# Preparing the first expert group inside the attention's steps 44 to 60, in a fused attention and mixture-of-experts kernel

## The chip, the cores and the metric

The kernel runs on one core of one Trainium2 chip. The metric is device time in microseconds (us) for one execution; the median of three runs of the kernel before is 740.07 us. One further execution was profiled, and all rows below are from it.

## The reference

64 batches of 128 tokens with 128 channels go through gated cross-attention (16 heads of 8 channels, 77 keys) and then through a gated mixture of 32 experts, of which each token uses 4.

```python
x = x + jnp.tanh(g_xattn[0]) * _L0_xattn_ref(_layernorm(x, axis=-1), ctx_1024, ctx_1024, fside, mask, ...)
x = x + jnp.tanh(g_ffn[0]) * _L0_ffn_ref(_layernorm(x, axis=-1), expert_sel, keys, values)
# attention: softmax(q k / sqrt(8) + mask) * group_prob, times v, times wo
# experts, xt of shape (8192, 128):
sel_logits = jnp.einsum('nd,ed->ne', xt, expert_sel)
gates = jax.nn.sigmoid(sel_logits)
sel_val, sel_idx = jax.lax.top_k(gates, N_HEADS)          # N_HEADS = 4
gate_full = jnp.zeros_like(gates).at[jnp.arange(N)[:, None], sel_idx].set(sel_val)
scores = jax.nn.relu(jnp.einsum('nd,edf->nef', xt, keys)) * gate_full[:, :, None]
out = jnp.einsum('nef,efv->nv', scores, values)
```

## The kernel before

The kernel is written engine by engine. Each engine has its own instruction stream in a fixed order, and semaphores (`wait_ge`, `then_inc`) tie the streams together. Nothing reorders instructions, so an instruction that waits holds everything behind it on its engine.

**The attention** runs as 64 steps, one batch each, software-pipelined: in step t TensorE (PE) makes the logits of batch t (L363 to L375, four PSUM banks 0 to 3), the transposed weights of batch t-1 (`turn_d` L409, `turn_p` L418), the head outputs of batch t-2 (`heads`, L439) and the output product of batch t-3 (L456, into the first quarter of PSUM bank 5, `bank_p`). `turn_p` overwrites all of bank 5 in the same step. ScalarE (ACT) does the exponentials (L626 in two halves, L670), copies out of PSUM (L633, L644, L647, L653, L657) and the first layernorm (L639). VectorE (DVE) takes row maxima (L874, L891), sums (L866), `wT` (L898), the shifted logits (L905) and writes the residual `x1` into `x_all` (L886). GpSimd (POOL) makes the weighted probabilities (`wmain` L1132, `wrem` L1139), the block form of the keys `kblk` (L1153), the 16-bit mask (L1157) and, in parts over the steps, the fp16 halves of the expert weights (`split_part`, L1171 to L1175). Steps 32 to 59 are a hardware loop of four steps; 60 to 66 are written out (63 is the last with logits, 64 to 66 drain).

**SyncE (SP)** issues all steady transfers in one queue. `reload(k)` sends, each after its own wait, the mask of batch k+2, its `prob_g`, the context of batch k+4 and `probT` of batch k+2; POOL's `kblk` for a batch waits for its mask. After `reload(61)` SP runs `spread(0, 0)`: when ACT has put the gates of expert group 0 into `gates_all`, it stores them to DRAM, waits for that store, and then broadcasts them back in eight cuts of two transfers each of 256 KB (`gates_wide`, L320).

**The experts** run as 16 groups of four batches (512 tokens), each 16 blocks of 128 hidden channels. A block is three PE products up (L525 to L527, into one of four banks), DVE's `hidden` (relu times `gates_wide`, L1018), ACT's high half (L701), POOL's low half (L1183), and four blocks later three PE products down (L541 to L543). Before a group can start it must be prepared: `normed` (ACT, four layernorms, L676), `turn_x` (PE, L483), `copy_x` (ACT, L683), `low_x` (DVE, L960), `select` (PE, twelve small products, L496 to L498), `gate_exp` (ACT, L689), the gate chain on DVE (`gates` L970 and L972 to `gates_kept` L1009), `turn_g` (PE, L504) and `copy_g` (ACT, L695). For group i+1 this runs inside `body(i)`. For group 0 there is no body before it; the kernel before does it at the end of steps 61 to 66:

```python
                if t == B - 3:
                    act.wait_ge(x1_ready, 2 * TILES)
                    normed(0)
                if t == B - 1:
                    copy_x(0, 0)
                if t == B:
                    ...
                    gate_exp(0)
                    normed(1)
                if t == B + 2:
                    copy_g(0)
```

## Time and profile before

| | |
|---|---|
| median of 3 runs | 740.07 us (738.74 to 741.19) |
| profiled execution, its own time | 741.89 us |
| its span, first to last instruction | 740.1 us |
| mean granted TensorE clock | 0.978 of full |
| busy: PE, ACT, DVE, POOL | 702.7, 539.8, 599.4, 585.9 us |
| attention, up to the first block of group 0 | 0 to 368 us |
| experts | 368 to 740 us |

The four busy times are sums over two phases with different limits, so they don't tell what the transition between the phases costs; for that the trace is read between 335 and 385 us. A matmul's end in the records is modelled and overlaps the next one's start, so lengths on PE are taken from start to start. The same holds for ACT and DVE, whose records also overlap a little.

### The profile page before, as it was taken

What the parts mean: (1) busy time and instruction counts of PE and PEld (TensorE: products, weight loads), DVE (VectorE), ACT (ScalarE), POOL (GpSimd) and SP (SyncE); (2) the same over time, 40 slices, a digit from 0 to 9 for tenths busy, and PEclk for the clock granted to TensorE, in tenths of its full rate; (3) what the DMA queues carried; (4) which work ended last, traced back from release to release, by engine and by line L of the source; (5) the groups of instructions that cost most, each with busy time, mean ns of one, the idle gap of its engine ahead of it and who ended that gap; (6) DMA issues with size and microseconds to landing.
All of it is one profiled execution on the core that took longest, in us unless ns stands there. A gap on an engine that the chain in (4) does not pass through costs nothing.

```text
span 740.1 us, 22331 instructions
## 1 busy us (share of the span) xinstructions
PE 702.7 (95%) x5988; PEld 429.1 (58%) x5988; DVE 599.4 (81%) x1546; ACT 539.8 (73%) x1930; POOL 585.9 (79%) x873
## 2 busy tenths in 40 slices
PE   6898999998999999999669998999999999999997
PEld 4566777776677777776424443444444444444443
DVE  6999999998899999999658897766677766677753
ACT  5798999999899999999536544555555565555553
POOL 2668988889988888887648877878878888888885
PEclk9999999999999999999969999999999999999999
DMA  9422222222222222222087878888889988889983
GB/s 347 153 62 53 69 69 65 72 60 68 60 65 67 66 64 72 63 67 56 3 208 184 187 180 196 200 193 203 202 201 226 213 201 193 201 201 217 231 195 89
DMA packets 69680, 102.17 MB, mean 138 GB/s; under 512 B 16896, under 2 KB 52096, under 8 KB 69120
## 3 DMA queue, kind: packets, MB, share of 16 engines
q1 hardware_dynamic: 68624, 96.99, 54.2%
q10 hardware_dynamic: 1008, 4.59, 1.5%
q8 instruction: 23, 0.38, 0.2%
q14 instruction: 25, 0.20, 0.1%
HBM read 96.31 MB, written 5.24 MB: 137 GB/s over the span
## 4 chain that ended last, share of the span: by engine, by line
PE 71%; ACT 12%; DVE 6%; issue 5%; POOL 3%; DMA 2%; ACTq 0%; POOLq 0%; DVEq 0%; SPq 0%
PE ps L525 7%; PE ps L526 7%; PE ps L527 7%; PE ps L541 7%; PE ps L543 7%; PE ps L542 7%; ACT soft L626 6%; PE ps L439 4%; PE ps L363 3%; PE ps L418 3%; PE ps L396 3%; PE ps L409 3%; PE ps L375 3%; DMA mask_in<-in_mask 2%; ACT xn L639 1%
## 5 line engine op out<-in xcount | busy, mean ns | idle before, releaser
L1183 POOL TENSOR_TENSOR hid_lo<-hid,hid_hi 128x512 f16<-128x512 f32 x256 | 293.1, 1159 | 76.0 <-ACT hid_hi L701 64.2
L701 ACT CAST hid_hi<-hid 128x512 f16<-128x512 f32 x256 | 156.6, 617 | 164.0 <-DVE hid L1018 163.8
L1018 DVE SCALAR_TENSOR_TENSOR hid<-ps,gates_wide 128x512 f32<-128x512 f32 x256 | 175.8, 688 | 103.6 <-PE ps L527 69.3
L626 ACT ACTIVATE soft<-ps,negmax 128x77 f32<-128x77 f32 x512 | 171.3, 421 | 11.2 <-DVE negmax L874 11.0
L626 ACT ACTIVATION_READ_ACCUMULATOR soft<-ps,negmax 128x1 f32 x512 | 145.9, 302 | 0.0
L1132 POOL TENSOR_TENSOR wmain<-soft,prob_g 128x512 f32<-128x512 f32 x64 | 76.0, 1187 | 48.1 <-ACT soft L626 48.1
L525 PE MATMUL ps<-x_hi,keys_hi 128*128 128x512 f16 x256 | 98.9, 386 | 0.0
L526 PE MATMUL ps<-x_lo,keys_hi 128*128 128x512 f16 x256 | 98.7, 385 | 0.0
L527 PE MATMUL ps<-x_hi,keys_lo 128*128 128x512 f16 x256 | 98.5, 385 | 0.0
L541 PE MATMUL ps<-hid_hi,values_hi 128*128 128x512 f16 x256 | 97.5, 381 | 0.7 <-ACT hid_hi L701 0.4
L542 PE MATMUL ps<-hid_hi,values_lo 128*128 128x512 f16 x256 | 97.5, 381 | 0.0
L543 PE MATMUL ps<-hid_lo,values_hi 128*128 128x512 f16 x256 | 97.5, 381 | 0.0
L874 DVE TENSOR_REDUCE negmax<-ps 128x4 f32<-128x308 f32 x128 | 55.2, 472 | 10.8 <-PE ps L375 10.1
L1153 POOL TENSOR_TENSOR kblk<-kT,w 128x308 f32<-128x308 f32 x64 | 45.1, 705 | 19.2 <-ACT kT L644 10.3
L363 PE MATMUL ps<-kblk,qT 32*128 32x308 f32 x512 | 53.1, 484 | 2.3 <-ACT qT L647 1.6
L905 DVE TENSOR_TENSOR soft<-ps,negmax 128x308 f32<-128x308 f32 x128 | 54.6, 467 | 0.0
L891 DVE TENSOR_REDUCE negmax<-ps 128x4 f32<-128x308 f32 x128 | 54.3, 465 | 0.0
L866 DVE TENSOR_REDUCE sums<-soft 128x8 f32<-128x616 f32 x64 | 50.2, 785 | 4.8 <-ACT soft L670 0.9
L670 ACT ACTIVATE soft<-soft 128x616 f32<-128x616 f32 x64 | 49.7, 776 | 0.2 <-DVE soft L905 0.2
L1139 POOL TENSOR_TENSOR wrem<-soft,prob_g 128x104 f32<-128x104 f32 x128 | 47.8, 395 | 0.0
L541 PEld LDWEIGHTS ps<-hid_hi,values_hi 128*128 128x128 f16 x256 | 25.1, 98 | 32.2 <-issue 1.5
L527 PEld LDWEIGHTS ps<-x_hi,keys_lo 128*128 128x128 f16 x256 | 25.4, 99 | 31.5 <-issue 2.2
(156 smaller groups left out, 1553.4 us busy)
## 6 DMA issues: line engine op xcount, KB each, us to landing
gates_wide<-gates_dram SPq DMA_DIRECT2D x256, 256.0 KB, 7.6
mask_in<-in_mask SPq DMA_DIRECT2D x64, 128.0 KB, 2.1
ctxT<-in_ctx SPq DMA_DIRECT2D x64, 102.5 KB, 2.0
...
```

The costliest lines, as they stand in the source:

```text
L363: pe.matmul(ps[:, bank_lg[r], 0:4 * KEYS], qT[rows, p, :], kblk[rows, p].rearrange("p a b -> p (a b)"), start=True, stop=False)
L525: pe.matmul(o, keys_hi[:, w], x2_hi[:, p, :], start=True, stop=False)
L526: pe.matmul(o, keys_hi[:, w], x2_lo[:, p, :], start=False, stop=False)
L527: pe.matmul(o, keys_lo[:, w], x2_hi[:, p, :], start=False, stop=True).then_inc(u_done, 1)
L541: pe.matmul(o, values_hi[:, w], hid_hi[:, s, :], start=(f == 0), stop=False)
L542: pe.matmul(o, values_lo[:, w], hid_hi[:, s, :], start=False, stop=False)
L543: pe.matmul(o, values_hi[:, w], hid_lo[:, s, :], start=False, stop=(f == BLOCKS - 1)).then_inc(down_done, 1)
L626: v = act.activation(soft[:, p, h * KEYS:(h + 1) * KEYS], ps[:, bank_lg[r], (h - 4 * r) * KEYS:(h - 4 * r + 1) * KEYS], ACT.Exp, bias=negm ...
L701: act.copy(hid_hi[:, f % RING, :], hid[:, f % LAG, :]).then_inc(hhi_ready, 1)
L1018: dve.scalar_tensor_tensor(hid[:, f % LAG, :], ps[:, bank_u[f % UP], :], 0.0, gates_wide[:, f, :], ALU.max, ALU.mult).then_inc(hid_ready, 1)
L1132: pool.tensor_tensor(wmain[:].rearrange("p c (e k) -> p c e k", e=2), pairs(0)[:, :, KREM:KREM + P].rearrange("p c (e k) -> p c e k", e=2) ...
L1183: pool.tensor_tensor(hid_lo[:, f % RING, :], hid[:, f % LAG, :], hid_hi[:, f % RING, :], ALU.subtract).then_inc(hlo_ready, 1)
```

## The change

Group 0 is prepared from step 44 on. The hardware loop now ends at step 43 and steps 44 to 63 are written out. ACT does one layernorm of group 0 at the end of each of the steps 44 to 47; PE turns them in steps 48 and 49 (two each) into the upper half of bank 5, beside the output product, and reads must be over before `turn_p` writes the bank; `select` is in step 50, the gate chain in steps 51 to 57 (its scores in `hid`, in SBUF), `turn_g` and `copy_g` in step 58. Group 1's layernorms are in steps 52 to 55. SP stores group 0's gates after `reload(59)` and puts the first two cuts of `gates_wide` ahead of `reload(60)` and `reload(61)`. The first two up blocks run in step 64, the third in 65, the fourth in 66. In `body(0)` the gate chain of group 1 is two blocks later. The last two weight blocks are split by POOL in steps 49 to 55.

```diff
 SHARE = 5
+LAST = 44
+NORMED, TURNED, SELECTED, GATED, OUT = LAST, LAST + 4, LAST + 6, LAST + 7, LAST + 14
...
-        bank_sg, bank_xy, bank_u, bank_y = 2, 1, (3, 0, 5, 4), (6, 7)
+        bank_sg, bank_xy, bank_u, bank_y = 2, 1, (3, 0, 4, 5), (6, 7)
...
         sel_done, egate_ready, gate_steps = sem("sel_done"), sem("egate_ready"), sem("gate_steps")
         gt_done = sem("gt_done")
 
@@ -236,8 +239,9 @@
             peeled(-3, FILL * UNROLL)
             looped(FILL, MID, early)
             peeled(MID * UNROLL, (MID + 1) * UNROLL)
-            looped(MID + 1, B // UNROLL - 1, late)
-            peeled(B - UNROLL, B + 3)
+            looped(MID + 1, LAST // UNROLL, late)
+            peeled(LAST, B)
+            return lambda t: peeled(t, t + 1)
...
-            for k in range(B - UNROLL, B - 2):
-                reload(k, k % 2, k % RING4, with_ctx=False)
...
-            def spread(i, p, and_store=False):
+            def keep(i, p):
 
                 sp.wait_ge(gates_copied, i + 1)
                 sp.dma_start(gates_dram[p].rearrange("e j n -> j e n"),
                              gates_all[:]).then_inc(gates_stored, 16)
                 sp.wait_ge(gates_stored, (i + 1) * 16)
+
+            def widen(i, p, c):
+
                 by_half = gates_dram[p].rearrange("(h f) j n -> h (f j n)", h=2)
+                cut = slice(c * CUT, (c + 1) * CUT)
+                after(sp, hid_ready, (i - 1) * BLOCKS + (c + 1) * CUT)
+                for h in range(2):
+                    src = by_half[h:h + 1, c * CUT * GT:(c + 1) * CUT * GT].broadcast_to([FE, CUT * GT])
+                    sp.dma_start(gates_wide[h * FE:(h + 1) * FE, cut, :].rearrange("p f n -> p (f n)"),
+                                 src).then_inc(wide_in[c], 16)
...
+            def spread(i, p, and_store=False):
+
+                keep(i, p)
...
+                    widen(i, p, c)
...
-            spread(0, 0)
+            keep(0, 0)
+            for k in range(B - UNROLL, B - 2):
+                widen(0, 0, k - B + UNROLL)
+                reload(k, k % 2, k % RING4, with_ctx=False)
+            for c in range(2, BLOCKS // CUT):
+                widen(0, 0, c)
...
+                    first_group_read(u + 1)
...
+                    first_group(t)
...
+                if isinstance(t, int) and t == B:
+                    up(0, 0, 0)
+                    up(0, 1, 0)
                 if batch(t - 1):
                     turn_p(t - 1)
...
+            def first_group(t):
+
+                if not isinstance(t, int):
+                    return
+                if t in (TURNED, TURNED + 1):
+                    pe.wait_ge(x2_ready, 1)
+                    for j in range(2):
+                        last = pe.transpose(ps[:, bank_p, (2 + j) * P:(3 + j) * P], x2[:, 2 * (t - TURNED) + j, :], ident[:])
+                    last.then_inc(xt_first if t == TURNED else xt_done, 1)
+                if t == SELECTED:
+                    pe.wait_ge(sel_split, 2)
+                    select(0, 0)
+                if t == OUT:
+                    turn_g(0)
+
+            def first_group_read(t):
+
+                if isinstance(t, int) and t == TURNED:
+                    pe.wait_ge(xlo_first, 1)
+                if isinstance(t, int) and t == TURNED + 1:
+                    pe.wait_ge(xlo_ready, 1)
+                if isinstance(t, int) and t == SELECTED:
+                    pe.wait_ge(egate_ready, 1)
+                if isinstance(t, int) and t == OUT:
+                    pe.wait_ge(gates_copied, 1)
...
@@ -512,13 +558,12 @@
                     pe.wait_ge(xlo_ready, 1)
                     pe.wait_ge(shifted, B)
                     pe.wait_ge(exp_done[0], B)
+                    pe.wait_ge(keys_split, 2 * BLOCKS)
+                if isinstance(i, int) and i == 0 and f == 2:
+                    pe.wait_ge(d_copied, B)
+                if isinstance(i, int) and i == 0 and f == 3:
                     pe.wait_ge(p_copied, B)
-                    pe.wait_ge(d_copied, B)
-                    pe.wait_ge(keys_split, 2 * (BLOCKS - 2))
-                if isinstance(i, int) and i == 0 and f == 2:
                     pe.wait_ge(x1_ready, B)
-                if isinstance(i, int) and i == 0 and f == BLOCKS - 2:
-                    pe.wait_ge(keys_split, 2 * BLOCKS)
                 after(pe, hid_ready, n - UP + 1)
                 w = slice(f * P, (f + 1) * P)
...
-                for f in range(BLOCKS):
+                for f in range(LAG if isinstance(i, int) and i == 0 else 0, BLOCKS):
...
             def extra(t):
 
-                if t == B - 1:
-                    turn_x(0)
-                if t == B:
-                    select(0, 0)
-                if t == B + 2:
-                    turn_g(0)
-
-            steps(pe, step, extra)
+                pass
+
+            run = steps(pe, step, extra)
+            run(B)
+            turn_x(1)
+            run(B + 1)
+            up(0, 2, 0)
+            run(B + 2)
+            up(0, 3, 0)
+            select(1, 1)
...
+                first_group(t)
...
+            def first_group(t):
+
+                if not isinstance(t, int):
+                    return
+                if t in (TURNED, TURNED + 1):
+                    half = slice((t - TURNED) * 2 * P, (t - TURNED + 1) * 2 * P)
+                    act.wait_ge(xt_first if t == TURNED else xt_done, 1)
+                    act.wait_ge(x1_ready, t - 2)
+                    act.copy(x2_hi[:, 0, half], ps[:, bank_p, 2 * P:4 * P]).then_inc(xhi_first if t == TURNED else xhi_ready, 1)
+                if t == SELECTED:
+                    act.wait_ge(unscale_ready, 2)
+                    act.wait_ge(yscale_ready, 2)
+                    act.wait_ge(x1_ready, t - 2)
+                    gate_exp(0)
+                if t == OUT:
+                    act.wait_ge(x1_ready, t - 2)
+                    copy_g(0)
...
+                if t == NORMED:
                     act.wait_ge(x1_ready, 2 * TILES)
-                    normed(0)
-                if t == B - 1:
-                    copy_x(0, 0)
-                if t == B:
-                    act.wait_ge(unscale_ready, 2)
-                    act.wait_ge(yscale_ready, 2)
-                    gate_exp(0)
-                    normed(1)
-                if t == B + 2:
-                    copy_g(0)
-
-            steps(act, step, extra)
-            act.wait_ge(x1_ready, B)
+                if NORMED <= t < NORMED + TILES:
+                    v = normal(0, t - NORMED)
+                    if t == NORMED + TILES - 1:
+                        v.then_inc(x2_ready, 1)
+                if t == SELECTED + 2:
+                    act.wait_ge(xt_done, 1)
+                if SELECTED + 2 <= t < SELECTED + 2 + TILES:
+                    v = normal(1, t - SELECTED - 2)
+                    if t == SELECTED + 1 + TILES:
+                        v.then_inc(x2_ready, 1)
+
+            run = steps(act, step, extra)
+            run(B)
+            run(B + 1)
+            copy_x(1, 1)
+            for f in range(LAG):
+                high(0, f)
+            gate_exp(1)
...
+                if isinstance(t, int) and t in (TURNED, TURNED + 1):
+                    half = slice((t - TURNED) * 2 * P, (t - TURNED + 1) * 2 * P)
+                    dve.wait_ge(xhi_first if t == TURNED else xhi_ready, 1)
+                    dve.tensor_tensor(x2_lo[:, 0, half], ps[:, bank_p, 2 * P:4 * P], x2_hi[:, 0, half],
+                                      ALU.subtract).then_inc(xlo_first if t == TURNED else xlo_ready, 1)
...
+                        later = 2 if isinstance(i, int) and i == 0 else 0
                         if f == 0:
                             low_x(i + 1, 1 - p)
-                        if f == 2:
+                        if f == 2 + later:
                             gates(i + 1)
-                        if f == 3:
+                        if f == 3 + later:
                             gates_top(i + 1)
-                        if f == 4:
+                        if f == 4 + later:
                             gates_against(i + 1)
-                        if f == 5:
+                        if f == 5 + later // 2:
                             gates_more(i + 1)
-                        if f == 6:
+                        if f == 6 + later // 2:
                             gates_rank(i + 1)
-                        if f == 7:
+                        if f == 7 + later // 2:
                             gates_kept(i + 1)
...
-                if t == B - 1:
-                    low_x(0, 0)
-                if t == B:
+                if t == GATED:
                     gates(0)
+                if t == GATED + 2:
                     gates_top(0)
+                if t == GATED + 3:
                     gates_against(0)
-                if t == B + 1:
+                if t == GATED + 4:
                     gates_more(0)
+                if t == GATED + 5:
                     gates_rank(0)
+                if t == GATED + 6:
...
-            steps(dve, step, extra, early=early_stats)
+            run = steps(dve, step, extra, early=early_stats)
+            run(B)
+            hidden(0, 0)
+            hidden(0, 1)
+            run(B + 1)
+            low_x(1, 1)
+            hidden(0, 2)
+            run(B + 2)
+            hidden(0, 3)
...
-                if B <= t < B + 2:
-                    split_block(BLOCKS - 2 + t - B)
+                if TURNED <= t < TURNED + 2 * UNROLL and t % 2 == 1:
+                    i = BLOCKS - 2 + (t - TURNED) // UNROLL
+                    for part in range(t % UNROLL - 1, t % UNROLL + 1):
+                        split_part(i, slice(i * P, (i + 1) * P), part, scaled_late, scaled_end, BLOCKS - 2)
```

**SP's queue after its loop.** `probT` in the first row is the last transfer of the loop's last step, `reload(59)`; `gates_dram` is the store of the gates. Before:

```order
L271 DMA probT<-in_fsideT 128x128
L263 DMA mask_in<-in_mask 128x256
L267 DMA prob_g<-in_fside 128x77
L271 DMA probT<-in_fsideT 128x128
L263 DMA mask_in<-in_mask 128x256
L267 DMA prob_g<-in_fside 128x77
L271 DMA probT<-in_fsideT 128x128
L311 DMA gates_dram<-gates_all 4x32x128
L320 DMA gates_wide<-gates_dram 64x1024 x16
```

In the changed kernel:

```order
L275 DMA probT<-in_fsideT 128x128
L312 DMA gates_dram<-gates_all 4x32x128
L323 DMA gates_wide<-gates_dram 64x1024 x2
L267 DMA mask_in<-in_mask 128x256
L271 DMA prob_g<-in_fside 128x77
L275 DMA probT<-in_fsideT 128x128
L323 DMA gates_wide<-gates_dram 64x1024 x2
L267 DMA mask_in<-in_mask 128x256
L271 DMA prob_g<-in_fside 128x77
L275 DMA probT<-in_fsideT 128x128
L323 DMA gates_wide<-gates_dram 64x1024 x12
```

The mask of batch 62 stood right behind the loop; it is now third, behind the store (whose completion SP waits for) and two 256 KB transfers, and the mask of batch 63 is behind two more.

**PE in step 64, from the last row of its `heads` on** (wmain is `turn_p`, x is `turn_x` of group 1, keys_hi and keys_lo belong to an up block). Before:

```order
L439 MATMUL ps<-wT,vmain 32x128 x8
L418 MATMUL ps<-w,wmain 128x128 x4
L471 MATMUL ps<-w,wrem 128x128 x2
L473 MATMUL ps<-w,rexp 128x128
L496 MATMUL ps<-sel_hi,x_hi 128x32
L497 MATMUL ps<-sel_lo,x_hi 128x32
L498 MATMUL ps<-sel_hi,x_lo 128x32
L496 MATMUL ps<-sel_hi,x_hi 128x32
```

In the changed kernel:

```order
L454 MATMUL ps<-wT,vmain 32x128 x8
L570 MATMUL ps<-x_hi,keys_hi 128x512
L571 MATMUL ps<-x_lo,keys_hi 128x512
L572 MATMUL ps<-x_hi,keys_lo 128x512
L570 MATMUL ps<-x_hi,keys_hi 128x512
L571 MATMUL ps<-x_lo,keys_hi 128x512
L572 MATMUL ps<-x_hi,keys_lo 128x512
L433 MATMUL ps<-w,wmain 128x128 x4
L490 MATMUL ps<-w,wrem 128x128 x2
L492 MATMUL ps<-w,rexp 128x128
L528 MATMUL ps<-w,x 128x128 x4
L472 MATMUL ps<-wo_g,oT 128x128
```

Where the select products of group 0 followed the step, there are now two up blocks ahead of its `turn_p`, and `turn_x` of group 1 behind it. The third up block stands in the same way ahead of the last output product (oT), the fourth behind it.

**DVE at the end of the changed kernel's step 56**, from `oT` on (hid holds the scores, rank is `rank2`); before, the row behind `oT` was `sums`:

```order
L1001 TENSOR_TENSOR oT<-ps,ct 128x128
L1086 TENSOR_TENSOR rank<-hid,n_above 128x128
L1090 SCALAR_TENSOR_TENSOR hid<-rank,hid 128x128
L942 TENSOR_REDUCE sums<-soft 128x8
L950 TENSOR_REDUCE negmax<-ps 128x4 x2
```

Two operations of the gate chain (in steps 51 to 57 between one and four of them) now stand between the end of a step and the sums and maxima of the next one.

## Rows read from the trace of the kernel before

**Rows 1.** Busy time by stretch; PEclk is the granted TensorE clock.
```profile
320.00:330.00 10.00, 10.00 (x128) 7.44 (x127) 9.34 (x26) 10.00 (x49) 8.35 (x17) 1.00 0.28 66
...
374.00:376.00 2.00, 0.00 (x0) 0.00 (x0) 0.00 (x0) 0.00 (x0) 0.00 (x0) 0.50 1.04 240
```

**Rows 2.** ACT in order of time, steps 60 to 64.
```profile
340.06 0.79 ACT L670 ACTIVATE soft<-soft 128x616 f32<-128x616 f32 x1
...
345.20 0.72 ACT L670 ACTIVATE soft<-soft 128x616 f32<-128x616 f32 x1
345.83 1.63 ACT L676 ACTIVATE x<-x_all,offset_all,rstd_all 128x128 f32<-128x128 f32 x4
347.37 0.56 ACT L633 COPY wT<-ps 128x512 f32<-128x512 f32 x1
...
351.33 0.77 ACT L670 ACTIVATE soft<-soft 128x616 f32<-128x616 f32 x1
...
362.03 0.34 ACT L689 ACTIVATE ps<-ps,neg_unscale_sel 128x128 f32<-128x128 f32 x1 [2.40 <-PE ps L498]
```

**Rows 3.** DVE in order of time, steps 60 and 61, then group 0's gate chain.
```profile
340.47 0.28 DVE L920 TENSOR_TENSOR oT<-ps,ct 128x128 f32<-128x128 f32 x1
340.88 0.79 DVE L866 TENSOR_REDUCE sums<-soft 128x8 f32<-128x616 f32 x1
341.87 0.86 DVE L874 TENSOR_REDUCE negmax<-ps 128x4 f32<-128x308 f32 x2 [0.19 <-PE ps L375]
...
362.74 0.97 DVE L972 RECIPROCAL ps<-ps 128x128 f32<-128x128 f32 x1
...
366.07 0.27 DVE L988 TENSOR_REDUCE n_above<-above 128x4 f32<-128x128 f32 x1
...
367.92 0.27 DVE L886 TENSOR_TENSOR x_all<-ps,xb 128x128 f32<-128x128 f32 x1
```

**Rows 4.** SP's transfers in order of time; then landing times of `gates_wide` transfers.
```profile
339.96 0.34 SPq L263 DMA_DIRECT2D mask_in<-in_mask  x1
...
368.94 0.68 SPq L311 DMA_DIRECT2D gates_dram<-gates_all  x1
371.49 10.09 SPq L320 DMA_DIRECT2D gates_wide<-gates_dram  x16
...
DMA to landing us min/median/max: 3.5/7.1/10.7
```

**Rows 5.** Landing times of the masks; POOL's `kblk` of batch 62.
```profile
DMA to landing us min/median/max: 2.2/2.3/2.9
...
342.58 0.71 POOL L1153 TENSOR_TENSOR kblk<-kT,w 128x308 f32<-128x308 f32 x1
```

**Rows 6.** PE in order of time, steps 62 to 64 and group 0; last a stall in group 2.
```profile
345.68 0.80 PE L363 MATMUL ps<-kblk,qT 32*128 32x308 f32 x8
...
351.75 0.80 PE L363 MATMUL ps<-kblk,qT 32*128 32x308 f32 x8
...
355.81 0.38 PE L471 MATMUL ps<-w,wrem 128*128 128x128 f32 x2
...
358.21 0.46 PE L456 MATMUL ps<-wo_g,oT 128*128 128x128 f32 x2 [1.26 <-ACT wT L633]
...
364.54 0.46 PE L456 MATMUL ps<-wo_g,oT 128*128 128x128 f32 x2 [2.63 <-ACT wT L633]
...
384.58 0.38 PE L525 MATMUL ps<-x_hi,keys_hi 128*128 128x512 f16 x1
...
385.23 0.38 PE L541 MATMUL ps<-hid_hi,values_hi 128*128 128x512 f16 x1
...
448.37 0.20 PE L496 MATMUL ps<-sel_hi,x_hi 128*128 128x32 f16 x1 [2.85 <-DVE x_lo L960]
```

**Rows 7.** DVE's first `hidden` of group 0, and the stretch behind group 2's stall.
```profile
376.23 0.69 DVE L1018 SCALAR_TENSOR_TENSOR hid<-ps,gates_wide 128x512 f32<-128x512 f32 x1 [8.04 <-DMA gates_wide<-gates_dram]
...
450.00:452.00 2.00, 2.00 (x7) 0.74 (x6) 1.70 (x3) 0.62 (x1) 1.04 (x2) 0.55 1.02 219
```

70 lines of the change are left out of this document (39 added, 31 removed).

## The prediction

> **What bounds the kernel now.** I read the busy time by stretch first. In the middle of the attention PE and ACT are both busy 10.00 of 10 us, and DVE 9.34 [rows 1]. ACT's own rows say which of the two sets the pace: its `L670` follows itself after 5.14 us (340.06, 345.20), and when four extra layernorms of 1.54 us are put into its stream (345.83 to 347.37), the next interval is 6.13 us [rows 2]. The extra work shows up almost whole, so in a step ACT has nothing to spare; PE needs a little under 5.0 us and waits the rest. DVE has a gap of only 0.19 us before its maxima [rows 3]. So three engines are within some 0.3 us of the step's length, and whatever is added to ACT costs its length, while DVE hides 0.2 to 0.3 us per step.
>
> The second view is PE in order of time after step 60 [rows 6]. Waits appear: 1.26 us and 2.63 us for ACT, whose `wT` copy stands behind group 0's preparation. Then DVE's first `hidden` of group 0 starts at 376.23 after 8.04 us of waiting for `gates_wide` [rows 7]: the gates were stored only at 368.94 and the broadcasts issued from 371.49 on [rows 4]. In this hole PE is at half clock (0.50 at 374 to 376, [rows 1]), that is 1.2 instead of 2.4 GHz, and it stays so for the first blocks. At 384.58 the seventh up block of group 0 starts and from there on an up or down block takes 0.65 us (to 385.23) [rows 6]. From the logits of batch 62 (345.68) to that block the kernel before takes 38.90 us. This stretch is what the change can shorten; before it, the change only adds. The experts behind it are bound by PE and are not edited, except that group 1's gate chain in `body(0)` is later.
>
> **What it adds to steps 44 to 58.** On ACT: eight layernorms at 1.54 us per four are 3.1 us [rows 2]. Two half copies of `x_hi` in steps 48 and 49: ACT's part lies between a 128x128 operation (0.3) and a 128x512 copy (0.5), and DVE's subtraction behind it stands ahead of the shifted logits that ACT's last exponential waits for; I take 0.35 us each, 0.7 together. `gate_exp` 0.3 us (by its row, 0.34 less the overlap) and `copy_g` 0.25 [rows 2]. On DVE: the reciprocal of 128x128 takes 0.97 us [rows 3], with the addition ahead of it 1.3 us, placed at 340.75 of a step, where `sums` would start at 340.88 and the maxima have 0.19 us to spare [rows 3]: 0.95 us in step 51. The row is a reciprocal in PSUM and the new one is in SBUF; half and once its length bound it (0.5 to 1.1). The six small operations from `n_above` to `gsel` take 1.85 us (366.07 to 367.92, [rows 3]), in three pairs. The first pair lies beside a layernorm that delays ACT by 0.39 us anyway; the other two cost 0.6 less 0.3, so 0.6 us together. `gates_top` and `gates_against` lie beside layernorms too and cost nothing; without that cover they would cost 0.2 us each. PE's transposes, `select` and `turn_g` are under 0.3 us in any step and PE has that much. POOL gets 1.2 us in four steps, and it idles 0.7 to 1.0 us in each step with its results needed over 1 us after they are ready; I take nothing (up to 0.3 each if that is wrong). Sum: 3.1 + 0.7 + 0.55 + 0.95 + 0.6 = **5.9 us** (range 5.0 to 7.5). That the steps are written out instead of looped I cost at nothing: steps 60 and 61, written out, follow in 5.14 us as well.
>
> **What SP's new order does.** In the kernel before, the mask of batch 62 is issued at 339.96 [rows 4] and lands 2.2 to 2.9 us later, just ahead of `kblk` at 342.58 [rows 5]. Now the store of the gates is issued in its place. By the rows the store takes 2.55 us until SP goes on (368.94 to 371.49) and a broadcast 0.63 us to issue (16 in 10.09) [rows 4]. So, on the clock of the kernel before, the two broadcasts go out at 342.5 and 343.1 and the mask at 343.8. The bounds for its landing: 2.2 us, if the broadcasts don't hold it up (346.0), and 10.7 us, the longest landing of a broadcast in a queue of sixteen (354.5) [rows 4, 5]. The first pair before landed by 376.23, that is 4.7 us after the first issue [rows 7]; at 240 GB/s [rows 1] the mask's 128 KB are another 0.5 us. I take 342.5 + 4.7 + 0.5 = 347.7. `kblk` takes 0.7 us, PE's logits of batch 62 start at 348.4 instead of 345.68: a new **wait of 2.7 us** (1.0 to 9.5). Behind `kblk` on POOL stand the mask's conversion, `xb` and `wmain`; PE needs them at its `turn_p`, 3.5 us after the logits, so they follow with 0.2 us. The mask of batch 63 is behind two more broadcasts, but everything has slipped by 2.7 us when POOL wants it, and I count no second wait.
>
> The Trainium skill says in DMA: Bandwidth & Descriptors, section Queues, rings and completion order, that each of the DMA engines consumes its descriptors in ring order; that speaks against putting a small urgent transfer behind 512 KB in one queue, and by it the wait is 2.7 us; without it the sum would be 1.7 us lower. The rows agree with it as far as they go: landings grow from 3.5 to 10.7 us within a train of sixteen.
>
> **The end of the attention and group 0's first blocks, now.** PE's work from the logits of batch 62 on: steps 62 and 63 at 4.4 us each (351.75 to 355.81, and 0.33 of transposes) 8.8; step 64 3.2 (358.21 to 362.03 less `select` and its way to ACT); step 65's output product and heads 1.0 (inside 364.54 to 366.07); step 66 0.2; four up blocks 2.6, `turn_x(1)` 0.45, `select(1)` 0.3, and two up and two down blocks until the seventh up block starts, 2.6 [rows 3, 6]. Together 19.2 us at full clock. Waits: 2.7 for the mask; 0.2 for POOL; 1.0 in step 64, where PE still waits for ACT's copy of `turn_p(62)`, which stands behind the exponentials of step 63 (1.26 before [rows 6]); 0.2 in step 65; 0.9 ahead of the fourth up block, which waits for the last `x1` on DVE, behind `low_x(1)` and a `hidden` of 0.6 us each. Sum 5.0. The broadcasts are no wait any more: the twelve left go out right after step 62 and are issued in 7.5 us, before the fourth `hidden`. Then the later gate chain of group 1: two pieces per block beside the token statistics from block 8 on make DVE's `gsel` about 0.7 us late for `turn_g(1)`: 0.7. And the clock: both a wait of 2.63 us and one of 2.85 us before were followed by half clock; behind the latter the granted clock was 0.57 for 4 us [rows 6, 7], which costs 4 x 0.43 = 1.7 us of PE's work; part of that is hidden in waits for ACT in step 63, I take 1.5. Total 19.2 + 5.0 + 0.7 + 1.5 = 26.4 us instead of 38.90: **12.5 us less**.
>
> **Sum.** 12.5 - 5.9 = 6.6 us. Against the profiled execution's own 741.89 us (span 740.1) that is 735.3; it was 1.8 us above the median, and against the median 740.07 us it gives **733.5 us**.
>
> **Rivals.**
> 1. The mask isn't held up by the broadcasts (wait of 1.0 us). For it: transfers run on many engines at once and landings scatter. Then PE doesn't idle long enough for the clock to fall: 1.7 + 1.5 us less, 730.3.
> 2. The steps 44 to 58 cost more than their parts: three engines are near the step's length and a DVE wait for ACT in mid-step pushes both; 7.5 instead of 5.9. With a second clock fall in steps 64 to 66, where PE waits 1.0 and 0.9 us, another 1.5. 736.6. For it is that three engines have little slack; against, that four layernorms cost 1.0 us more in one interval, not 2.
> 3. The other side: the mask lands like a late broadcast. It decides at a wait of 2.7 + 6.6 = 9.3 us, after which the kernel isn't faster; at the bound of 9.5 us, with a clock stretch as long as before's behind it, 742. Against it: only two broadcasts stand ahead, not fifteen.
> 4. The change doesn't do what it says: the first blocks wait for `gates_wide` or for the weights all the same. Against: the store is issued over 15 us ahead of the first `hidden`. If half of the 8.04 us came back, 737.5.
>
> Apart from these, the wait of 2.85 us in group 2 [rows 6] comes from DVE work that isn't edited, but it can come out shorter or longer by 1 to 2 us.
>
> **How the numbers follow.** What a measurement of this kernel can tell from no change is 0.3%, 2.2 us, so faster is below 737.9 us. Forecast (731.8 to 735.5): 0.50. Rival 1 (729 to 731.8): 0.20. Rival 2 (735.5 to 737.9): 0.17. Rival 4, 0.05, of which half is within 2.2 us. Rival 3, 0.08, half within, half slower. Faster 0.89, same 0.07, slower 0.04. The range from 729.0 to 737.5 takes in the forecast, most of rivals 1 and 2, and leaves out under 2 in 10.
>
> **What would show it in the changed profile.** ACT's intervals of `L670`'s successor at 5.5 us in steps 44 to 47 and 52 to 55, about 6.1 in step 51; the two at 5.5 in 48 and 49. SP: about 3.8 us between the last looped `probT` and the mask. POOL waiting some 5 us for the mask of batch 62, PE 2.7 us for `kblk`. No wait of DVE for `gates_wide`. No half clock in group 0's blocks, but a short stretch in step 62 or 63. From the logits of batch 62 to the seventh up block 26.4 us. I would be wrong above all if the mask came much earlier or later, or if the clock stayed low for long behind that wait.

## The result and the profile after

The changed kernel takes 737.05 us (median of 9 runs, 735.99 to 738.44), the kernel before beside it 740.07 us (9 runs, 738.74 to 742.71): ratio 0.9957, 95% interval 0.9941 to 0.9972. That is 3.0 us faster, where 6.6 us were forecast (733.5 us). The median lies inside the stated range of 729.0 to 737.5, near its upper end. The profiled executions, 741.89 and 737.05 us (spans 740.1 and 735.1), differ by 4.8 us.

Line numbers in rows of after are its own. ACT: `L671` exponentials, `L716` the last one of a step (`L626`, `L670` before), `L678` the `wT` copy, `L726` the half copy, `L738` a layernorm. PE: `L377` logits, `L433` `turn_p`, `L472` output product, `L541` `select`, `L570` the first product of an up block. DVE: `L979` the half `x_lo`, `L1055` to `L1099` the gate chain in the order of before's `L970` to `L1009`. POOL: `L1233` `wmain`, `L1254` `kblk`.

**The steps that carry the preparation.** The distance from one `L716` to the next is the length of a step. Three such rows of after, around the step in which `gates(0)` runs (start, duration; before, such a step takes 5.15 us):

```profile
291.98 0.80 ACT L716 ACTIVATE soft<-soft 128x616 f32<-128x616 f32 x1
...
297.20 0.73 ACT L716 ACTIVATE soft<-soft 128x616 f32<-128x616 f32 x1
...
303.91 0.72 ACT L716 ACTIVATE soft<-soft 128x616 f32<-128x616 f32 x1
```

So from step 50 to 51 it is 5.22 us, and from 51 to 52 it is 6.71. All distances, worked out in the same way (the first column is the step whose last exponential opens the interval):

| interval | what is added | after minus 5.15 us, each | forecast |
|---|---|---|---|
| 44 to 46 | a layernorm each | 0.32, 0.30, 0.31 | 0.39 each |
| 47, 48 | layernorm and half copy; half copy | 1.13, 0.42 | 0.39 + 0.35, 0.35 |
| 49, 50 | `select`, `gate_exp` | 0.19, 0.07 | 0.3 together |
| 51 | `gates(0)`: addition, reciprocal | 1.56 | 0.95 |
| 52, 53 | layernorms, `gates_top` | 0.32, 0.29 | 0.39 each |
| 54, 55 | layernorms, `gates_against`, `n_above` and scan | 0.59, 0.56 | 0.39 each |
| 56, 57 | `rank` pair; `kept` pair, `turn_g`, `copy_g` | 0.63, 0.67 | 0.85 together |
| 58 to 60 | nothing | -0.08, 0.06, 0.01 | 0 |
| sum | | 7.35 | 5.9 |

**VectorE's gate operations.** DVE in steps 51 to 57 of after: first what stands before and behind `gates(0)`, then of each later piece its own rows.

```profile
297.62 0.28 DVE L1001 TENSOR_TENSOR oT<-ps,ct 128x128 f32<-128x128 f32 x1
297.81 1.03 DVE L1055 TENSOR_SCALAR hid<-hid 128x128 f32<-128x128 f32 x1
298.88 0.95 DVE L1057 RECIPROCAL hid<-hid 128x128 f32<-128x128 f32 x1
...
315.14 0.28 DVE L1070 TENSOR_TENSOR above<-hid,best 128x128 f32<-128x128 f32 x1
315.34 1.27 DVE L1071 TENSOR_TENSOR hid<-hid,best 128x128 f32<-128x128 f32 x1
...
321.18 0.27 DVE L1076 TENSOR_REDUCE n_above<-above 128x4 f32<-128x128 f32 x1
321.37 0.96 DVE L1080 TENSOR_TENSOR_SCAN hid<-late,hid 128x128 f32<-128x128 f32 x1
...
326.88 0.82 DVE L1086 TENSOR_TENSOR rank<-hid,n_above 128x128 f32<-128x128 f32 x1
...
332.67 0.82 DVE L1095 TENSOR_TENSOR kept<-hid,above 128x128 f32<-128x128 f32 x1
```

And POOL's product `wmain` in the same steps:

```profile
297.58 1.18 POOL L1233 TENSOR_TENSOR wmain<-soft,prob_g 128x512 f32<-128x512 f32 x1
...
315.18 1.29 POOL L1233 TENSOR_TENSOR wmain<-soft,prob_g 128x512 f32<-128x512 f32 x1 [1.04 <-ACT soft L671]
...
320.87 1.19 POOL L1233 TENSOR_TENSOR wmain<-soft,prob_g 128x512 f32<-128x512 f32 x1
...
326.37 1.19 POOL L1233 TENSOR_TENSOR wmain<-soft,prob_g 128x512 f32<-128x512 f32 x1 [0.90 <-ACT soft L671]
...
332.15 1.19 POOL L1233 TENSOR_TENSOR wmain<-soft,prob_g 128x512 f32<-128x512 f32 x1 [1.53 <-ACT soft L671]
```

Five operations with 128x128 results are long: 1.03, 1.27, 0.96, 0.82 and 0.82 us, beside 0.28 for `above`, which has the same shape and two inputs in SBUF as well and started 0.04 us before `wmain` did (315.14 and 315.18). Each of the five ends 0.08 to 0.27 us behind the end of a `wmain` that began ahead of it: 298.84 and 298.76, 316.61 and 316.47, 322.33 and 322.06, 327.70 and 327.56, 333.49 and 333.34. So they look like operations that stand still until POOL's is over. Not every operation does: the reduction `n_above`, with one input in SBUF, took its 0.27 us in the middle of a `wmain` (321.18, inside 320.87 to 322.06). `sums`, the first operation of the next step, follows behind them in DVE's queue, so the next maxima and the exponentials are late too.

**The half copy.** DVE in step 48 of after, and the wait of PE for it:

```profile
279.84 0.42 DVE L979 TENSOR_TENSOR x_lo<-ps,x_hi 128x256 f16<-128x256 f32 x1 [0.45 <-ACT x_hi L726]
280.18 0.85 DVE L986 TENSOR_TENSOR soft<-ps,negmax 128x308 f32<-128x308 f32 x2
...
280.41 0.63 PE L433 MATMUL ps<-w,wmain 128*128 128x128 f32 x4 [0.47 <-DVE x_lo L979]
```

DVE idles 0.45 us for ACT's half copy, does 0.42 us of work, and only then come the shifted logits (280.18), which ACT's last exponential needs. PE waits 0.47 us.

**The end of the attention.** SP of after, from the last `probT` of the loop's kind on:

```profile
347.50 0.33 SPq L275 DMA_DIRECT2D probT<-in_fsideT  x1
348.04 0.68 SPq L312 DMA_DIRECT2D gates_dram<-gates_all  x1
350.92 1.14 SPq L323 DMA_DIRECT2D gates_wide<-gates_dram  x2
352.11 0.59 SPq L267 DMA_DIRECT2D mask_in<-in_mask  x1
```

The store takes 2.88 us until SP goes on, two broadcasts go out, and the mask of batch 62 is issued at 352.11. POOL's `kblk` of that batch and PE's logits behind it:

```profile
356.32 0.70 POOL L1254 TENSOR_TENSOR kblk<-kT,w 128x308 f32<-128x308 f32 x1 [5.59 <-DMA mask_in<-in_mask]
...
357.12 0.80 PE L377 MATMUL ps<-kblk,qT 32*128 32x308 f32 x8 [3.27 <-issue]
...
368.92 0.46 PE L472 MATMUL ps<-wo_g,oT 128*128 128x128 f32 x2 [1.21 <-ACT wT L678]
...
377.17 0.38 PE L570 MATMUL ps<-x_hi,keys_hi 128*128 128x512 f16 x1 [0.92 <-DVE x_all L962]
...
380.70 0.38 PE L570 MATMUL ps<-x_hi,keys_hi 128*128 128x512 f16 x1
...
386.31 0.33 PE L550 MATMUL ps<-w,gsel 128*128 128x128 f32 x1 [0.26 <-DVE gsel L1099]
```

POOL waits 5.59 us for the mask, PE 3.27 us for `kblk`: [rows 5, 6] had no such wait in step 62. Later PE waits 1.21 us for `wT`, 0.92 us for the last `x1`, and 0.26 us for `gsel` of group 1. The seventh up block, at 384.58 in [rows 6], starts at 380.70. DVE has no wait for `gates_wide` any more; the one of 8.04 us in [rows 7] is gone.

The granted clock (last but two of the columns: the stretch, its length, busy time of the five engines with their counts, PEclk, DMA share, GB/s) behind the wait, and around the wait that [rows 6] places in group 2. (By the code it stands at the start of group 3, ahead of `select` for group 4.)

```profile
358.00:359.00 1.00, 1.00 (x7) 0.95 (x6) 0.79 (x3) 0.20 (x1) 1.00 (x2) 0.60 0.17 43
359.00:361.00 2.00, 2.00 (x11) 1.37 (x9) 2.00 (x7) 2.00 (x14) 2.00 (x5) 0.50 0.00 0
...
362.00:364.00 2.00, 2.00 (x32) 1.30 (x25) 1.52 (x4) 1.34 (x4) 1.56 (x3) 1.00 0.58 145
...
450.00:452.00 2.00, 2.00 (x12) 1.05 (x11) 2.00 (x7) 1.72 (x3) 2.00 (x2) 1.00 1.07 240
440.00:470.00 30.00, 27.15 (x151) 13.01 (x151) 21.82 (x44) 16.34 (x31) 24.09 (x22) 1.00 0.87 202
...
444.99 0.19 PE L541 MATMUL ps<-sel_hi,x_hi 128*128 128x32 f16 x1 [2.85 <-DVE x_lo L1041]
```

After the wait of 3.27 us it falls to half (1.2 GHz) for some 3 us; step 62 takes PE 6.04 us (357.12 to 363.16) in place of 4.4, so the clock costs 1.6 us. After the other wait of 2.85 us (444.99), which is as long as before [rows 6], it stays at 1.00 in this execution, where [rows 7] has 0.55 in the kernel before.

### The profile page after: what moved, and what is told of

Same layout as the page of the kernel before. It is cut to its first block, busy times and chain, and to the rows that moved or that the text cites. A ratio compares the mean times of both kernels' runs of the same rounds, so it can differ in the third digit from the quotient of the medians.

```text
span 735.1 us, 22079 instructions
## 1 busy us (share of the span) xinstructions
PE 697.7 (95%) x5988; PEld 427.8 (58%) x5988; DVE 601.9 (82%) x1547; ACT 541.3 (74%) x1931; POOL 586.8 (80%) x873
## 3 DMA queue, kind: packets, MB, share of 16 engines
HBM read 96.31 MB, written 5.24 MB: 138 GB/s over the span
## 4 chain that ended last, share of the span: by engine, by line
PE 62%; ACT 15%; DVE 11%; issue 6%; POOL 2%; DMA 2%; ACTq 0%; POOLq 0%; DVEq 0%; SPq 0%
ACT soft L671 9%; PE ps L570 7%; PE ps L572 7%; PE ps L571 7%; PE ps L586 7%; PE ps L588 7%; PE ps L587 7%; PE ps L454 3%; PE ps L377 2%; PE ps L433 2%; ACT xn L684 2%; PE ps L410 2%; DMA mask_in<-in_mask 2%; PE ps L423 2%; PE ps L389 2%
## 5 line engine op out<-in xcount | busy, mean ns | idle before, releaser
L671 ACT ACTIVATE soft<-ps,negmax 128x77 f32<-128x77 f32 x512 | 171.8, 425 | 17.2 <-DVE negmax L950 17.1
L671 ACT ACTIVATION_READ_ACCUMULATOR soft<-ps,negmax 128x1 f32 x512 | 143.3, 304 | 0.0
L1233 POOL TENSOR_TENSOR wmain<-soft,prob_g 128x512 f32<-128x512 f32 x64 | 76.1, 1190 | 47.4 <-ACT soft L671 46.9
L570 PE MATMUL ps<-x_hi,keys_hi 128*128 128x512 f16 x256 | 97.0, 379 | 0.9 <-DVE x_all L962 0.9
L572 PE MATMUL ps<-x_hi,keys_lo 128*128 128x512 f16 x256 | 97.0, 379 | 0.0
L571 PE MATMUL ps<-x_lo,keys_hi 128*128 128x512 f16 x256 | 97.0, 379 | 0.0
L1254 POOL TENSOR_TENSOR kblk<-kT,w 128x308 f32<-128x308 f32 x64 | 45.2, 706 | 25.7 <-DMA mask_in<-in_mask 15.5
L377 PE MATMUL ps<-kblk,qT 32*128 32x308 f32 x512 | 51.9, 474 | 5.6 <-issue 3.5
L716 ACT ACTIVATE soft<-soft 128x616 f32<-128x616 f32 x64 | 50.2, 784 | 0.1
L678 ACT COPY wT<-ps 128x512 f32<-128x512 f32 x64 | 40.8, 637 | 7.1 <-PE ps L433 5.6
L423 PE MATMUL ps<-w,soft 128*128 128x128 f32 x256 | 40.7, 283 | 5.0 <-ACT qT L692 4.0
```

Of the source, the lines that this page charges most:

```text
L377: pe.matmul(ps[:, bank_lg[r], 0:4 * KEYS], qT[rows, p, :], kblk[rows, p].rearrange("p a b -> p (a b)"), start=True, stop=False)
L570: pe.matmul(o, keys_hi[:, w], x2_hi[:, p, :], start=True, stop=False)
L571: pe.matmul(o, keys_hi[:, w], x2_lo[:, p, :], start=False, stop=False)
L572: pe.matmul(o, keys_lo[:, w], x2_hi[:, p, :], start=False, stop=True).then_inc(u_done, 1)
L671: v = act.activation(soft[:, p, h * KEYS:(h + 1) * KEYS], ps[:, bank_lg[r], (h - 4 * r) * KEYS:(h - 4 * r + 1) * KEYS], ACT.Exp, bias=negm ...
L1233: pool.tensor_tensor(wmain[:].rearrange("p c (e k) -> p c e k", e=2), pairs(0)[:, :, KREM:KREM + P].rearrange("p c (e k) -> p c e k", e=2) ...
```

## The experiments

They were made on three chips; each ratio is to the kernel before, run on the same chip in turns (its medians were 742.16, 741.39 and 742.58 us). Theory at the start: the change gives 12 us at the group's start and pays 7.35 us for it in the steps; another 5 us are not had, because the mask waits behind the store and the broadcasts. Rival: the gates' placing is harmless and what was lost lies in the written-out steps, or in the up blocks that interrupt steps 64 to 66.

One marker is used in all of them: the distance from the start of the last exponential of step 41, ahead of everything that changed, to the start of the seventh up block of group 0. It is 142.38 us before (242.20 to 384.58) and 137.77 after (242.93 to 380.70), 4.6 less.

**Masks first.** SP reads the two masks back ahead of the store of the gates and all broadcasts:

```diff
-            keep(0, 0)
             for k in range(B - UNROLL, B - 2):
-                widen(0, 0, k - B + UNROLL)
                 reload(k, k % 2, k % RING4, with_ctx=False)
-            for c in range(2, BLOCKS // CUT):
+            keep(0, 0)
+            for c in range(BLOCKS // CUT):
                 widen(0, 0, c)
```

> The changed kernel with SP's old order: reload(60) and reload(61) first, then the store of group 0's gates and all sixteen broadcasts; everything else as changed. Theory (the masks stand behind the store and the broadcasts in one queue): POOL's 5.59 us wait for the mask of batch 62 goes back to under 1 us, PE's 3.27 us wait ahead of the logits of batch 62 is gone, and so is the half clock of some 3 us behind it, which made that step's PE work 1.6 us longer; 4.5 to 5 us less than the changed kernel, about 732.3. The broadcasts are still in time: the first hidden of group 0 comes over 10 us after reload(61). Rival (the time is only moved: the broadcasts, issued some 8 us later, are now late for the first blocks): DVE waits for gates_wide, and 0 to 2 us are left of it, 735 to 737.

Measured: 732.62 us (4 runs, 732.11 to 734.18), ratio 0.9874 (0.9852 to 0.9897). SP of this kernel, POOL's `kblk` of batch 62, the first row of PE in this stretch that has a wait, and the clock:

```profile
347.20 0.34 SPq L267 DMA_DIRECT2D mask_in<-in_mask  x1
...
357.32 0.68 SPq L312 DMA_DIRECT2D gates_dram<-gates_all  x1
359.84 6.27 SPq L323 DMA_DIRECT2D gates_wide<-gates_dram  x10
...
349.83 0.71 POOL L1253 TENSOR_TENSOR kblk<-kT,w 128x308 f32<-128x308 f32 x1
...
363.48 0.46 PE L471 MATMUL ps<-wo_g,oT 128*128 128x128 f32 x2 [1.30 <-ACT wT L677]
...
352.00:372.00 20.00, 17.64 (x214) 12.57 (x213) 16.73 (x45) 14.74 (x60) 13.15 (x24) 1.00 0.63 147
```

The mask goes out with nothing ahead of it, POOL and PE don't wait, and the clock stays at 1.00. The seventh up block starts at 375.26; from step 41 (242.31) on that is 132.95 us, 4.8 less than after, and the wait (3.27) and the clock (1.6) make 4.9. The broadcasts, now from 359.84 on, still come in time. So both prices of the mask are shown by taking them away.

Most of the mask's delay comes from its issue. After was 0.84 us behind this kernel at step 60 already (its last exponential at 348.15, here at 347.31); less that, the mask was issued 4.1 us later there (352.11 against 347.20), 2.9 us of it while SP waited for its store, and used 5.7 us later (356.32 against 349.83). The other 1.6 us lie between issue and use.

The Trainium skill says in DMA: Bandwidth & Descriptors, section Queues, rings and completion order, that each DMA engine works through its descriptors in ring order. By that rule the mask has to let the 512 KB ahead of it pass; the trace agrees: issued behind two broadcasts it was used 4.2 us later (352.11 to 356.32), with none ahead within 2.6 us (347.20 to 349.83). Broadcasts that only share the bandwidth with the mask would look the same here; no run tells the two apart.

**Gates in mid-step.** The same gate operations of group 0, called behind the shifted logits in DVE's step and not at its end:

```diff
                     v.then_inc(shifted, 1)
+                first_gates(t)
                 if batch(t - 1):
...
+            def first_gates(t):
+                if not isinstance(t, int):
+                    return
                 if t == GATED:
                     gates(0)
```

> The changed kernel with group 0's gate chain in the middle of DVE's steps 51 to 57, behind the shifted logits, instead of at their ends. Theory (DVE operations with two SBUF inputs, or a fast one-input one, wait for POOL's wmain, which starts at the step's end, since both use one SBUF port): the addition, the scan, rank and kept (1.03, 0.96, 0.82 and 0.82 us now) come down, rank and kept to about 0.3; steps 52 and 56 to 58 are 0.4 to 0.7 us shorter each, 1.5 to 2 us in all, about 735.3. Rival (the operations are longer because their operands are in SBUF, or DVE simply has no slack): the durations stay at 0.8 to 1.0 us wherever they stand, and the time stays at 737.

Measured: 736.18 us (5 runs, 734.41 to 736.75), ratio 0.9916 (0.9896 to 0.9935). DVE's gate operations of this kernel (one line lower here) and POOL's `wmain` of the first of these steps:

```profile
296.80 0.22 DVE L1056 TENSOR_SCALAR hid<-hid 128x128 f32<-128x128 f32 x1
297.05 0.95 DVE L1058 RECIPROCAL hid<-hid 128x128 f32<-128x128 f32 x1
...
297.29 1.19 POOL L1238 TENSOR_TENSOR wmain<-soft,prob_g 128x512 f32<-128x512 f32 x1
...
313.50 0.28 DVE L1072 TENSOR_TENSOR hid<-hid,best 128x128 f32<-128x128 f32 x1
...
319.03 0.41 DVE L1081 TENSOR_TENSOR_SCAN hid<-late,hid 128x128 f32<-128x128 f32 x1
...
324.38 0.28 DVE L1087 TENSOR_TENSOR rank<-hid,n_above 128x128 f32<-128x128 f32 x1
...
329.92 0.28 DVE L1096 TENSOR_TENSOR kept<-hid,above 128x128 f32<-128x128 f32 x1
```

The five long operations take 0.22, 0.28, 0.41, 0.28 and 0.28 us here, together 1.5 in place of 4.9. Their work and that of `wmain` are the same; what changed is which of the two comes first. The intervals 51 and 54 to 57 are 5.88, 5.45, 5.45, 5.41 and 5.24 us in place of 6.71, 5.74, 5.71, 5.78 and 5.82: 2.3 us less, and from step 41 (242.64) to the seventh up block (378.13) it is 135.49 us, 2.3 less than after as well. The move also takes the operations out from in front of `sums`; how much of the 2.3 us that alone would give, no run tells. The reciprocal keeps its 0.95 us, and interval 51 is still 0.73 us above 5.15. In the medians the gain isn't clear of noise: 736.18 us beside 736.82 for a kernel on the same chip (below, "Up blocks behind the steps") that has the gate operations where the changed kernel has them.

The Trainium skill's page SBUF — State Buffer, section SBUF: two separate sides, says that VectorE and GpSimd share a port pair as an exclusive lock: of a VectorE operation in a two-port mode, or with two SBUF inputs against a GpSimd operation that reads SBUF, and the GpSimd operation, whichever starts first has the pair for its whole instruction. The trace agrees with it: five operations were held up, one with two SBUF inputs that had begun first (315.14) was not, and neither was the one-input reduction (321.18). The six operations from `n_above` to `gsel`, 1.85 us in [rows 3], take 3.7 us in the changed kernel and 1.9 in this one.

**Only written out.** The kernel before, with steps 44 to 59 written out and nothing else changed:

```diff
-            looped(MID + 1, B // UNROLL - 1, late)
-            peeled(B - UNROLL, B + 3)
+            looped(MID + 1, 11, late)
+            peeled(44, B + 3)
```

> The kernel before with nothing but steps 44 to 59 written out instead of looped. Theory: it costs nothing; steps 44 to 59 stay at 5.15 us and the time is that of before within 0.3%. Rival (part of what the changed kernel loses in these steps is code loading): steps of 5.2 us or more, 1 us or more slower.

Measured: 742.59 us (12 runs), ratio 1.0000 (0.9986 to 1.0015). Its steps 44 to 57 take 5.15 to 5.17 us each. Writing steps out costs nothing, as the prediction took it.

**Up blocks behind the steps.** The changed kernel with its first four up blocks, and their `hidden`, behind step 66 in place of between steps 64 to 66:

```diff
-                if isinstance(t, int) and t == B:
-                    up(0, 0, 0)
-                    up(0, 1, 0)
...
-            up(0, 2, 0)
...
-            up(0, 3, 0)
+            for f in range(LAG):
+                up(0, f, 0)
```

> The changed kernel with group 0's first four up blocks behind step 66 instead of between the last steps; the preparation stays in steps 44 to 60. Theory (the blocks fill waits of PE in steps 65 and 66): 2.6 us of PE work go behind the chain heads, oT, output product, x1; PE waits there some 1.5 to 2 us more than now, so 738.5 to 739. Rival (the waits are the same length with or without the blocks, since DVE's hidden and low_x hold up the last x1): no difference to the changed kernel, 737, within 0.5 us.

Measured: 736.82 us (5 runs, 736.08 to 738.40), ratio 0.9927 (0.9909 to 0.9946); my theory was wrong. The waits of PE between 361 and 383 us:

```profile
369.04 0.46 PE L472 MATMUL ps<-wo_g,oT 128*128 128x128 f32 x2 [1.21 <-ACT wT L675]
...
374.55 0.49 PE L472 MATMUL ps<-wo_g,oT 128*128 128x128 f32 x2 [0.40 <-DVE oT L998]
```

The first four up blocks start at 374.87, 375.52, 376.17 and 376.82, the seventh at 380.41. From step 41 (242.70) that is 137.71 us, after's 137.77; from the logits of batch 62 (357.19) it is 23.2 us, beside 23.6 in after, behind a wait for the mask that is 0.3 us longer here (3.57). PE's waits here are 1.21 and 0.40 us, 1.6 together; with the blocks between the steps they are 1.21 and 0.92 in the rows of after above, 2.1 together. So the blocks fill no hole between steps 64 and 66: what they take there is missing at the steps, whose last product is then later. Behind the steps is no worse than between them, and by these rows 0.4 us better.

**The changed kernel again**, on another chip, beside the next three:

> The changed kernel itself, beside the others on one chip, for a second measurement of the whole change. All theories: 0.995 to 0.997 of the kernel before, some 3 us faster. The profile gives the rest: if the granted clock falls behind the stall of group 2's third batch (440 to 470 us) its span should stand about 1.5 us above the first profile's 735.1; if not, it should repeat it.

Measured: 737.38 us (10 runs, 735.95 to 738.65), ratio 0.9950 (0.9934 to 0.9966). In its profile (span 734.9) PE waits 2.71 us for `kblk`:

```profile
355.61 1.41 PE L377 MATMUL ps<-kblk,qT 32*128 32x308 f32 x8 [2.71 <-issue]
```

That is less than the 3.27 of the first profile, but the granted clock is low for longer (0.50 from 355 to 360 us, 0.54 from 360 to 362): step 62 takes PE 7.34 us (355.61 to 362.95), 2.9 us more than 4.4. Wait and clock are 5.6 us together here and 4.9 in the first profile. From step 41 (242.22) to the seventh up block (380.49) it is 138.27 us, 4.1 less than before.

**Both repairs.** Masks first and gates in mid-step in one kernel; the edits are the two above.

> The changed kernel with the masks read back first and group 0's gate operations moved into the middle of VectorE's steps 51 to 57. Theory (the two causes are separate: a wait of TensorE for kblk at the group's start, and VectorE waiting for GpSimd's wmain in steps 52 and 55 to 58): both gains add, 7 to 8 us of the masks and about 2 of the gates, so 0.984 to 0.986 of the kernel before, some 11 us faster than it and 8 to 9 faster than the changed kernel. Rival (the gate work moved into the middle only shifts the wait to a later place before the group starts, so one of the two gains vanishes in the sum): within 1 us of the masks alone, 0.987.

Measured: 731.19 us (5 runs, 730.94 to 731.27), ratio 0.9868 (0.9845 to 0.9892). It was run once more on a third chip:

> Masks and gates together once more, beside the other two on one chip: 730.9 to 731.5 us, as before.

Measured: 731.50 us (4 runs, 730.00 to 731.75), ratio 0.9858 (0.9840 to 0.9876). In the first of the two the seventh up block starts at 373.51, 130.98 us from step 41 (242.53): 6.8 us less than after, where the repairs gave 4.8 and 2.3 apart. So they add up to within 0.3 us. In time it is 6.2 us on one chip (737.38 to 731.19).

**The norms of group 2.** PE's wait of 2.85 us for `x_lo` is the same in every kernel so far. Just ahead of it DVE works through 21 small operations on the variances of rows 88 to 127 of the table of both layernorms (the second layernorm of batches 24 to 63), several of them 1.1 us long beside POOL's `hid_lo`. Two kernels spread them evenly over up blocks 8 to 15, once on top of both repairs and once on the kernel before; two others begin with them in block 0 and end in block 10. The edits, each against the order before:

```diff
-                    if isinstance(i, int) and i == 2:
+                    if isinstance(i, int) and i == 2 and f >= 8:
                         if f == 8:
                             dve.wait_ge(bn2_ready, B)
-                            variance(5)
-                        if f == 11:
-                            root_guess(5)
-                            root_better(5, 0)
...
+                        for _ in range((3, 3, 2, 3, 3, 3, 2, 2)[f - 8]):
+                            next(late_norm)()
```

```diff
-                    if isinstance(i, int) and i == 2:
-                        if f == 8:
+                    if isinstance(i, int) and i == 2 and f < 11:
+                        if f == 0:
                             dve.wait_ge(bn2_ready, B)
...
+                        for _ in range((3, 3, 1, 1, 1, 1, 1, 1, 3, 3, 3)[f]):
+                            next(late_norm)()
```

> The same as masks and gates together, and in group 2 the variances, roots and offsets of rows 88 to 127 are spread evenly over up blocks 8 to 15, two or three operations each, in place of 8 in block 8 and 5 or 6 in blocks 11, 12 and 13. Theory: TensorE's wait of 2.85 us for x_lo in the third batch of group 2 comes from VectorE being late after those heaps, and the clock that falls behind it costs up to 1.6 us more: 2.5 to 4.5 us less than masks and gates together, about 0.979 to 0.981 of the kernel before. Rival: VectorE's work in that stretch is the same in sum, so the wait only moves; within 0.5 us of masks and gates together.

> The kernel before with only that spread of the norm operations of group 2; nothing of the change. Theory: the wait for x_lo goes, and with it the fall of the clock behind it: 2.5 to 4.5 us faster than the kernel before (0.994 to 0.997) and less scatter between its runs. Rival: the wait moves and nothing is gained, 1.000.

Measured: 731.33 us (5 runs), ratio 0.9870 (0.9846 to 0.9893), and alone 741.65 us (12 runs), ratio 1.0003 (0.9988 to 1.0017): nothing gained. What PE and ACT wait for in the first of them:

```profile
437.10 0.20 PE L540 MATMUL ps<-sel_hi,x_hi 128*128 128x32 f16 x1 [3.32 <-DVE x_lo L1041]
...
435.55 0.59 ACT L749 CAST x_hi<-ps 128x512 f16<-128x512 f32 x1 [1.79 <-DVE offset_all L1145]
```

ACT's `x_hi` of group 4 stands behind the wait for `offset_all`, the last of the 21, and spread out it ends no earlier. That gave the next reason, that the end of the chain counts:

> Masks and gates together, and in group 2 the norm operations of rows 88 to 127 begin in up block 0 and end in block 10 (3, 3, 1, 1, 1, 1, 1, 1, 3, 3, 3 of them), in place of ending in block 13 or, spread evenly, in block 15. In both earlier orders ScalarE's queue, which waits for the last of them (offset_all) before it copies group 4's x_hi, got it within 1 us of when TensorE already stood. Theory (what counts is when the last of the chain ends, not how it is heaped): the wait for x_lo goes, 2.9 us, and the fall of the clock behind it, 1.0 to 1.6 us: span 725 to 726.5 in place of 729.3, 0.981 to 0.983 of the kernel before. Rival (VectorE's own queue of hidden blocks is late, whatever the norms do): same as masks and gates together within 0.5 us, and a wait at the same place.

> The kernel before with only that earlier order of the norm operations. Theory: 2.5 to 4.5 us faster than the kernel before, 0.994 to 0.997, with a mean clock above 0.980. Rival: 1.000, wait at the same place.

Measured: 730.74 us (5 runs, 730.35 to 730.88), ratio 0.9846 (0.9831 to 0.9861), and alone 741.64 us (11 runs), ratio 0.9994 (0.9981 to 1.0008). The rows of the first of them: PE's waits in group 2 and at the start of group 3, SP's store of group 3's gates, and DVE's `hidden` behind it.

```profile
414.06 0.18 PE L540 MATMUL ps<-sel_hi,x_hi 128*128 128x32 f16 x1 [1.75 <-issue]
...
430.55 0.38 PE L585 MATMUL ps<-hid_hi,values_hi 128*128 128x512 f16 x1 [0.31 <-POOL hid_lo L1314]
...
434.55 0.38 PE L585 MATMUL ps<-hid_hi,values_hi 128*128 128x512 f16 x1 [1.21 <-POOL hid_lo L1314]
...
436.62 0.38 PE L585 MATMUL ps<-hid_hi,values_hi 128*128 128x512 f16 x1 [0.17 <-POOL hid_lo L1314]
...
429.31 0.57 SPq L312 DMA_DIRECT2D gates_dram<-gates_all  x1
...
436.82 0.69 DVE L1108 SCALAR_TENSOR_TENSOR hid<-ps,gates_wide 128x512 f32<-128x512 f32 x1 [1.62 <-DMA gates_wide<-gates_dram]
```

The wait for `x_lo` is gone, and in its place stand 1.75 us ahead of the `select` at 414.06, where the chain now begins, and 1.69 us in three waits for `hid_lo`: 3.4 us where both repairs on the same chip have 2.85 and one of 0.43. With one or three norm operations ahead of every piece, the gates are stored at 429.31; in both repairs on the same chip it was 426.38, so the broadcasts came 2.9 us later and `hidden` waited 1.62 us for them. The wait moved, as the rival of the spread kernels said; the early kernels' own rival, a wait at the same place, was wrong. That the kernel took 0.8 us less than both repairs beside it (731.50) lies within the intervals. It has the lowest ratio measured, 0.9846, and what of that goes beyond the two repairs isn't shown.

## Why the prediction missed

The direction was right, and so were the gain at the group's start and the price of the mask, in kind and nearly in size. Wrong was the price of the steps that carry the preparation, and the largest part of that error is a mechanism that the prediction doesn't have: VectorE waiting for GpSimd. The change gained 3.0 us, less than half of 6.6 (4.0 on another chip).

**The step that failed** is the sum for steps 44 to 58, "3.1 + 0.7 + 0.55 + 0.95 + 0.6 = 5.9 us", and in it the terms of the gate chain, 0.95 and 0.6. The sum measures 7.35:
- The gate chain on DVE, 0.95 + 0.6 together with `copy_g` 0.25 forecast as 1.8, costs 3.4 (interval 51, 1.56; intervals 54 and 55 less a layernorm of 0.31 each, 0.28 and 0.25; intervals 56 and 57, 0.63 and 0.67). The price was taken from rows in PSUM and without POOL's `wmain` beside them [rows 3]. In SBUF, at the end of DVE's step, they stand still while `wmain` runs. The mid-step run shows it: the five long operations fall from 4.9 to 1.5 us, and 2.3 us of the steps come back. "`gates_top` and `gates_against` cost nothing" holds for the first (0.32 and 0.29 with their layernorms) and not for the second.
- The half copies, 0.7, cost 1.2 (0.82 and 0.42). The ACT part was priced, DVE's idle time for it (0.45) was not. This was read from the trace; no run took it away.
- The layernorms, 3.1, cost 2.5, 0.31 each. They were priced at their whole length, 0.39 each, because "the extra work shows up almost whole" [rows 2]. Those rows say less: four in a row, 1.54 us of work, lengthened that interval by 0.99 (6.13 against 5.14).
- `gate_exp` 0.3 measures 0.26. The written-out steps cost nothing.

**The mask** was priced nearly right: wait 2.7, measured 3.27 (2.71 in the second profile); clock 1.5, measured 1.6 in the first profile and 2.9 in the second. That the longer clock stretch came behind the shorter wait stays unexplained. Rival 1, a mask that isn't held up, was wrong in this kernel. With the mask first there is neither wait nor fall of the clock: ratio 0.9874, where the rival's 730.3 us is 0.987 of 740.07; but this takes back 4.8 us, and the rival had 3.2.

**From the logits of batch 62 to the seventh up block** 26.4 us were forecast. Measured in the first profile, from where those logits would have stood without the wait, 357.12 - 3.27 = 353.85, to 380.70 it is 26.85, a gain of 12.05 us where 12.5 were forecast. Two misses nearly cancel in it: the 0.7 us for `turn_g(1)` comes behind the seventh block (0.26 at 386.31) and should not have been in this stretch, and without it the rest is 1.2 us longer than its 25.7: 0.7 in the wait and clock of the mask, 0.2 in step 64 (1.21 for 1.0), the rest in PE's work.

**Rival 2** (steps of 7.5, 736.6 us) came nearest, in part by luck. Its DVE wait for ACT in mid-step is there, 0.5 us above the forecast in the half copies; the larger excess, 1.6 us in the gate chain, has another cause than the one it names; and its second fall of the clock in steps 64 to 66, 1.5 of its 3.1 us, did not come: 1.00 from 362 to 384 us.

**What is left.** The steps (1.45 us) and the stretch behind them (0.45) are 1.9 of the 3.6 us missed. The forecast also carried over that the profiled execution before stood 1.8 us above its median; the changed kernel's stood at its median, and that is the rest; no run shows what those 1.8 us were made of. The clock behind the wait in group 2 is one source of such differences. The seventh up block starts 3.88 us earlier than before: 12.05 - 7.35, less 0.8 us that this execution was behind before step 44 already (the last exponential of step 41 starts at 242.20 before, at 242.93 after, and at 242.22 in the second profile of the changed kernel, so that is scatter). From the seventh up block to the end it is 355.5 us before, 354.4 in both profiles of the changed kernel, and 356.1 (734.2 - 378.13, 736.5 - 380.41) in the mid-step and blocks-behind runs, which have the same code there. The granted clock from 440 to 470 us is 1.00 in the two profiles of the changed kernel and 0.94 in before and in those other two. So 1.1 us of what the profiles show between before and after goes with this clock, and their 4.8 us stand beside 3.0 and 4.0 us in the medians of the two chips. Why the clock falls behind this wait in some executions and not in others stays open.
